# Gram matrices to layer 1's layout: fourteen rectangles from SBUF to SBUF in place of two stores and three loads through DRAM

**Trace summary.** How to read it: one execution, slowest core, us unless ns; L and a number is a source line. 1 busy time by engine, 2 the same in 40 slices (tenths; PEclk the granted TensorE clock), 3 DMA queues, 4 the chain that set the end, 5 groups by cost and what they waited for, 6 DMA issues and landing times.

```text
span 113.5 us, 3341 instructions
## 1 busy us (share of the span) xinstructions
PE 99.7 (88%) x1472; PEld 82.4 (73%) x1472; DVE 66.2 (58%) x104; ACT 56.2 (50%) x70; POOL 60.2 (53%) x66
## 2 busy tenths in 40 slices
PE   4929999999999999499999998599797799993990
PEld 4926788878888788277878897497576686973880
DVE  0039999999999899659997420046415035523023
ACT  4026049988937977860653657046737235210020
POOL 3777777777777777777776777777000000000000
PEclk9996799999999999999999999999999999999589
DMA  1999999996994799992212285422738711541000
GB/s 35 180 341 359 378 311 388 222 330 207 279 381 169 230 389 252 235 312 78 52 48 52 52 124 142 124 58 66 107 84 140 88 32 45 63 93 46 20 0 1
DMA packets 10018, 18.48 MB, mean 163 GB/s; under 512 B 2374, under 2 KB 5110, under 8 KB 9876
## 3 DMA queue, kind: packets, MB, share of 16 engines
q1 hardware_dynamic: 7716, 13.66, 43.7%
q0 software_dynamic: 1856, 3.80, 11.8%
q10 hardware_dynamic: 432, 0.81, 3.3%
HBM read 16.49 MB, written 1.77 MB: 161 GB/s over the span
## 4 chain that ended last, share of the span: by engine, by line
PE 39%; POOL 25%; DMA 20%; issue 10%; DVE 4%; ACT 1%; SPq 0%; DVEq 0%
POOL rows_sb L279 25%; PE bank L298 11%; PE bank L331 9%; PE bank L361 9%; DMA rows_sb<-tbl,ids_sb 7%; DMA gram_dump<-gram_sb 7%; PE bank L376 5%; DMA z<-gram_dump 5%; PE bank L310 3%; DVE gram_sb L485 2%; DMA ids_sb<-ids_rows 2%; PE bank L353 1%; DVE pre_sb L505 1%; DVE pre_sb L507 1%; ACT feat L415 1%
## 5 line engine op out<-in xcount | busy, mean ns | idle before, releaser
L279 POOL DMA_INDIRECT rows_sb<-tbl,ids_sb x58 | 59.3, 1022 | 18.8 <-issue 16.8
L298 PE MATMUL bank<-one_hot,hi 128*128 128x512 f32 (+1 forms) x104 | 42.4, 407 | 2.2 <-DVE lo L464 2.2
L476 DVE TENSOR_SCALAR one_hot<-ids_bc,row_no 128x1024 fp32r<-128x1024 int32 (+1 forms) x52 | 36.6, 746 | 10.7 <-DMA ids_bc<-ids_cols 7.4
L298 PE MATMUL bank<-one_hot,lo 128*128 128x512 f32 (+1 forms) x104 | 40.7, 392 | 0.0
L298 PEld LDWEIGHTS bank<-one_hot,hi 128*128 128x128 f32 x104 | 20.1, 193 | 6.9 <-DVE lo L464 2.9
L298 PEld LDWEIGHTS bank<-one_hot,lo 128*128 128x128 f32 x104 | 20.1, 194 | 3.6
L415 ACT ACTIVATE feat<-bank 128x512 f32<-128x512 f32 (+1 forms) x16 | 17.9, 1135 | 6.7 <-PE bank L310 6.6
L400 ACT ACTIVATE hi<-raw 128x1024 fp32r<-128x1024 f32 (+4 forms) x14 | 13.8, 1018 | 10.3 <-DMA raw<-tbl 10.3
L485 DVE COPY gram_sb<-bank 32x432 f32<-32x432 f32 (+2 forms) x18 | 9.9, 550 | 14.7 <-PE bank L331 14.5
L406 ACT ACTIVATE feat<-bank 128x512 f32<-128x512 f32 (+1 forms) x12 | 13.3, 1232 | 8.3 <-PE bank L298 8.3
L361 PE MATMUL bank<-z,w1p_sb 126*128 126x128 f32 (+1 forms) x96 | 14.3, 305 | 3.3 <-DMA z<-gram_dump 3.3
(11 more groups left out here) (16 smaller groups left out, 25.7 us busy)
## 6 DMA issues: line engine op xcount, KB each, us to landing
raw<-tbl SPq DMA_DIRECT2D x12, 256.0 KB, 6.2
raw<-tbl SPq DMA_DIRECT2D x8, 320.0 KB, 5.4
ids_bc<-ids_cols SPq DMA_DIRECT2D x4, 512.0 KB, 5.5
gram_dump<-gram_sb SPq DMA_DIRECT2D x8, 216.0 KB, 3.9
rows_sb<-tbl,ids_sb POOLq DMA_INDIRECT x58, 5.1
w1p_sb<-w_pairs SPq DMA_DIRECT2D x1, 756.0 KB
ids_bc<-ids_cols ACTq DMA_DIRECT2D x1, 512.0 KB, 6.1
raw<-tbl SPq DMA_DIRECT2D x4, 128.0 KB, 5.2
```

Source lines behind the costliest of these rows:

```text
L279: pool.indirect_dma_start(out=rows_sb[:, q % ROWS_RING, k, :], out_offset=None, in_=tables[GATHERED[s]][:, :], in_offset=bass.IndirectOffs ...
L298: last = pe.matmul(oh_bank[g % 2][e][:, OH_FROM[g]:], lhsT=part[:, g % 2, col:col + D], rhs=one_hots(g, c, e), start=(c == 0 and part is h ...
L476: dve.tensor_scalar(one_hots(g, c, 0, tabs), ids_bc[:, IDS_BASE[g]:IDS_BASE[g + 1]], row_no[CHUNKS[g]][:, c:c + 1], None, ALU.is_equal).th ...
```

**Timings so far.**

| what | value |
|---|---|
| time, median of 3 runs | 117.55 us (115.44 to 119.42) |
| profiled execution, its own time | 115.34 us |
| its span in the trace | 113.5 us |
| PE busy | 99.7 us, 88% of the span |
| chain that ended last, by engine | PE 39%, POOL 25%, DMA 20%, issue 10%, DVE 4% |
| of it, DMA gram_dump<-gram_sb | 7% |
| of it, DMA z<-gram_dump | 5% |
| PE idle ahead of layer 1 (L361), on z<-gram_dump | 3.3 us in 3 waits, the longest 2.0 us |
| granted PE clock, 102.1 to 104.1 us, 104.1 to 105.4 us, 105.4 to 109 us, 109 to 111 us | 1.00, 0.93, 0.55, 1.00 |

**Computes.**

```python
e = stack([tbl_f[ids[:, f]] for f in range(26)], axis=1)        # 512 x 26 x 128
x = concatenate([r_bottom_output[:, None, :], e], axis=1)       # 512 x 27 x 128
z = einsum('bfd,bgd->bfg', x, x)[:, TRIU_I, TRIU_J]             # 512 x 351
h = concatenate([z, r_bottom_output], axis=1)                   # 512 x 479
h = maximum(h @ W_top1 + b_top1, 0)                             # 512 x 512
h = maximum(h @ W_top2 + b_top2, 0)                             # 512 x 256
y = h @ W_top3                                                  # 512 x 1
```

**Patch.** The DRAM buffer and its two stores per tile go away. The pairs are cut into fourteen rectangles of slots by vectors, and one transfer for each copies it from `gram_sb` straight to `z`: one rectangle makes chunk 0, six make chunk 1 and seven chunk 2. Layer 1 of a chunk waits for all the transfers of that chunk. SP issues all fourteen for tiles 0 to 2; for the last tile SP issues the even ones and ACT the odd ones, behind its last copy of Gram matrices and ahead of its share of layer 1's output for tile 2. The rows of the weights follow the new order of pairs.

```diff
--- before.py
+++ after.py
@@ -90,16 +90,21 @@
 
 
 
-K_STEPS = 14
-F_PER_CHUNK = 9
+
+
+
+RECTANGLES = [(0, 0, 9, 13, 14),
+              (1, 9, 4, 13, 14), (1, 0, 6, 6, 7), (1, 0, 3, 3, 3), (1, 0, 2, 1, 2), (1, 3, 2, 4, 2), (1, 13, 3, 16, 4),
+              (2, 13, 7, 20, 7), (2, 6, 6, 7, 6), (2, 13, 2, 14, 2), (2, 16, 3, 17, 3), (2, 20, 3, 23, 4),
+              (2, 20, 2, 21, 2), (2, 23, 3, 24, 3)]
 Z_CHUNKS = 3
-Z_FS = [9, 9, 8]
-Z_ROWS = [n * K_STEPS for n in Z_FS]
+Z_ROWS = [sum(n * m for chunk, _, n, _, m in RECTANGLES if chunk == c) for c in range(Z_CHUNKS)]
+Z_FIRST = [sum(n * m for chunk, _, n, _, m in RECTANGLES[:i] if chunk == RECTANGLES[i][0])
+           for i in range(len(RECTANGLES))]
+Z_DMAS = [sum(chunk == c for chunk, *_ in RECTANGLES) for c in range(Z_CHUNKS)]
 
 
 def program(nc, ids_rows, ids_cols, tables, bottom_t, w1_pairs, w1_bottom, b1, w2, b2, w3, out):
-    dump = nc.dram_tensor("gram_dump", (TILES, SLOTS, F, P), F32, kind="Internal").ap()
-
     ctx = ExitStack()
     with ctx:
         def sb(name, shape, dt=F32):
@@ -160,7 +165,6 @@
         s_gram = sem("s_gram")
         s_gram_dve = sem("s_gram_dve")
         s_gram_act = sem("s_gram_act")
-        s_dump = [[sem(f"s_dump{t}_{h}") for h in range(2)] for t in range(TILES)]
         s_z = [[sem(f"s_z{t}_{c}") for c in range(Z_CHUNKS)] for t in range(TILES)]
         s_l1 = sem("s_l1")
         s_h1_act = sem("s_h1_act")
@@ -209,6 +213,12 @@
             src = gram_bank[u % GRAM_RING][j * SLOTS:(j + 1) * SLOTS, 0:n * F]
             return (src.rearrange("p (n g) -> p g n", g=F),
                     gram_sb[t * SLOTS:(t + 1) * SLOTS, :, first + n * j:first + n * (j + 1)])
+
+        def rectangle(t, i):
+
+            c, row, rows, col, cols = RECTANGLES[i]
+            return (z[Z_FIRST[i]:Z_FIRST[i] + rows * cols, t % 2, c, :],
+                    gram_sb[t * SLOTS + row:t * SLOTS + row + rows, col:col + cols, :])
 
         @block.sync
         def _(sp):
@@ -227,7 +237,7 @@
                         src = tables[f].rearrange("(p c) d -> p c d", c=m)[:, first:end, :]
                         dst = piece(raw, g, h)[:, e, :].rearrange("p (c d) -> p c d", d=D)
                         sp.dma_start(dst, src).then_inc(s_raw[g % 2][h], 16)
-            sp.dma_start(w1p_sb[0:Z_ROWS[0], :, :], w1_pairs).then_inc(s_weights, 16)
+            sp.dma_start(w1p_sb[:, :, :], w1_pairs).then_inc(s_weights, 16)
             sp.dma_start(w1b_sb[:, :], w1_bottom).then_inc(s_weights, 16)
             sp.dma_start(w2_sb[:, :, :], w2).then_inc(s_weights, 16)
             sp.dma_start(w3_bc[:, :], w3.partition_broadcast(P)).then_inc(s_weights, 16)
@@ -237,20 +247,12 @@
 
                 sp.wait_ge(s_gram_dve, FILLS_TO[t + 1])
                 sp.wait_ge(s_gram_act, FILLS_TO[t + 1])
-                for h in range(2):
-                    slots = slice(h * SLOTS // 2, (h + 1) * SLOTS // 2)
-                    src = gram_sb[t * SLOTS + slots.start:t * SLOTS + slots.stop, :, :]
-                    sp.dma_start(dump[t, slots, :, :], src).then_inc(s_dump[t][h], 16)
                 if t >= 2:
 
                     sp.wait_ge(s_l1, N_L1 * (t - 1))
-                for c in range(Z_CHUNKS):
-
-                    if c < 2:
-                        sp.wait_ge(s_dump[t][c], 16)
-                    src = bass.AP(dump.tensor, t * SLOTS * F * P + c * F_PER_CHUNK * (F + 1) * P + P,
-                                  [[(F + 1) * P, Z_FS[c]], [P, K_STEPS], [1, P]])
-                    sp.dma_start(z[0:Z_ROWS[c], t % 2, c, :], src).then_inc(s_z[t][c], 16)
+                for i in range(0, len(RECTANGLES), 2 if t == LAST else 1):
+                    dst, src = rectangle(t, i)
+                    sp.dma_start(dst, src).then_inc(s_z[t][RECTANGLES[i][0]], 16)
 
             sp.wait_ge(s_y, TILES)
             sp.dma_start(out.rearrange("(p t) n -> p (t n)", t=TILES), y_sb[:, :]).then_inc(s_out, 16)
@@ -355,7 +357,7 @@
 
             def layer_1(t, c):
 
-                pe.wait_ge(s_z[t][c], 16)
+                pe.wait_ge(s_z[t][c], 16 * Z_DMAS[c])
                 k = Z_ROWS[c]
                 for n in range(N_L1):
                     product = pe.matmul(l1_ps(t, n), lhsT=w1p_sb[0:k, c, n * P:(n + 1) * P],
@@ -422,6 +424,14 @@
                     src, dst = gram_block(u, j)
                     last = act.activation(dst, src, ACT.Copy)
                 last.then_inc(s_gram_act, 1)
+                if u == FILLS_TO[TILES] - 1:
+
+                    act.wait_ge(s_gram_dve, u + 1)
+                    act.wait_ge(s_gram_act, u + 1)
+                    act.wait_ge(s_l1, N_L1 * (LAST - 1))
+                    for i in range(1, len(RECTANGLES), 2):
+                        dst, src = rectangle(LAST, i)
+                        act.dma_start(dst, src).then_inc(s_z[LAST][RECTANGLES[i][0]], 16)
 
             def layer_1_out(t, c):
                 if c < Z_CHUNKS - 1:
@@ -592,15 +602,14 @@
     n_pairs = F * (F - 1) // 2
 
 
-    w1_pairs = np.zeros((Z_ROWS[0], Z_CHUNKS, H1), w1.dtype)
+    w1_pairs = np.zeros((P, Z_CHUNKS, H1), w1.dtype)
     seen = set()
-    for f in range(F - 1):
-        for k in range(1, K_STEPS + 1):
-            a, b = (f, f + k) if f + k < F else (f + 1, f + k - F)
-            row = pair_row(SLOT_FEATURE[a], SLOT_FEATURE[b])
-            if row not in seen:
-                seen.add(row)
-                w1_pairs[f % F_PER_CHUNK * K_STEPS + k - 1, f // F_PER_CHUNK] = w1[row]
+    for (c, row, rows, col, cols), first in zip(RECTANGLES, Z_FIRST):
+        for at, (a, b) in enumerate((a, b) for a in range(row, row + rows) for b in range(col, col + cols)):
+            pair = frozenset((a, b))
+            if a != b and pair not in seen:
+                seen.add(pair)
+                w1_pairs[first + at, c] = w1[pair_row(SLOT_FEATURE[a], SLOT_FEATURE[b])]
     assert len(seen) == n_pairs
 
     def by_partition(x):
```

**Outcome.** Change in run time: +4.5%.

The changed kernel took 122.16 us in the median of five executions (120.0 to 125.29), the kernel before 115.88 us on the same chip. The ratio is 1.045, with a 95% interval of 1.028 to 1.062: the change is slower. The profile shown here is of an execution of 120.33 us, from a later run of the same kernel.

A forecast was written before the change was run, and what follows sets the result against it. In the last third PE was taken to work almost without a gap, except where layer 1 waits for z. Savings of 1.4 us (tail) and 1.2 us (first tile), about 2.5 us off 117.55, gave 115.0 us, range 112.6 to 118.2.

The forecast's parts named there:

- The size of an issue: Issuing the rectangles on the queues: 0.45 us each, so the last tile's seven issues per queue take 3.2 us.
- Tiles 1 and 2: Layer 1 of the two middle tiles: PE finds z already there, so no cost or gain was counted.
- Tile 0: PE's wait for the first tile's first chunk goes, 1.2 us saved; chunk 2, last of fourteen, comes just in time.
- The last tile: Tail: z lands by about 103 us, not 105.39, but ACT's issues delay layer 2; 0.8 to 2.0 us saved, say 1.4.
- The clock: Tail: PE idles 1.3 us ahead of layer 2, so the slow clock may return and take about 1.2 us.
- The rival: Issues cost 0.75 us, tile 0's chunk 2 comes 2.5 us late, ACT delays layer 2, clock falls: about 120 us; slower 0.15.

**Why the prediction was wrong.**

The kernel got 4.5% slower (interval 2.8 to 6.2%), and 2% faster was forecast, 115.0 us. The main cause is the number of transfers on SP's queue. Each rectangle took about 0.73 us to issue, nearly whatever its size, so SP needed 10.8 us for tile 1's fourteen, and chunk 2 of tiles 0, 1 and 2, the chunk issued last, came 1.95, 2.57 and 2.47 us after PE was ready for it. What shows it best is a pair of kernels with nearly the same bytes, 189 and 180.5 KB a tile. Moved in three transfers they gave 108.21 us; in fourteen, eleven of them single rows of 512 bytes, 122.08 us (on two chips, where the kernel before took 115.99 and 115.55 us). Below, the middle is the stretch from the first issue that moves Gram matrices to the end of the last Gram copy, and the tail is what follows.

- *The size of an issue.* The step that failed is "I estimate 0.45 us for a rectangle, as most are small", from which the forecast added up the time of each queue. It measured 0.73 us in the median. The loads through DRAM had already taken 0.75 us each, and the estimate leaned on the small size of most rectangles, which does not help.
- *Tiles 1 and 2.* The prediction said that they find their z there, and put no cost on them. That held before the change. At 0.45 us an issue it would have held after it too: by an estimate from the trace tile 1's z would have been there at about 89 us, and PE was ready for it at 91.05. At 0.73 us it didn't: from the first of fourteen issues to the landing of the last it took 11.9 us, and SP passes its lateness on to the next tile. With the rectangles in tiles 0 to 2 alone, the middle was as long as in the change, 38.52 us against 32.22 before.
- *Tile 0.* The forecast took off 1.2 us, the wait for chunk 0. That wait went, but a wait of 1.95 us for chunk 2 came in its place.
- *The last tile.* The forecast of 0.8 to 2.0 us saved had the right parts (a shorter way for z, an output that ACT holds back) and the wrong size. ACT's seven issues took 5.8 us, not 3.2, and its output of tile 2's layer 1 came at 108.49. With rectangles in the last tile alone, PE waited 4.53 us for that output and the tail was 2.4 us longer than before. In the whole change PE was held by tile 2's chunk 2 until 105.54 us anyway and then waited only 1.58 us for ACT's output. Its tail was 0.57 us longer than before: PE was idle 1.94 us more in it, but the 61 matmuls took 1.37 us less, at a mean granted clock of 0.98 against 0.89. A slip in the sum is small beside this: three times 1.16 us for layer 1's matmuls of the last tile is 3.5 us and not 3.3, and they took 2.84.
- *The clock.* The prediction allowed 1.2 us for it in the tail. In the change's trace the clock stayed up in the tail (0.98) and fell in the middle, to a mean of 0.60 and 0.59 in the 4 us behind the waits for tiles 0 and 1. The same 896 matmuls kept PE busy 3.49 us longer there. The other 2.81 us of the middle's 6.30 were more idle time.
- *The rival.* The strongest way to slower was stated rightly: an issue as dear as a load's, 0.75 us, chunk 2 late, ACT held, about 120 us. It got a chance of 0.15. Its time came as near as it did partly by luck: it had only tile 0's chunk late, not those of tiles 1 and 2, and it had the clock fall while ACT holds layer 2 back, where the trace shows it up.

The idea itself, one hop in place of two, is worth having. With three copies a tile from SBUF to SBUF (the right number of bytes, but not every pair) PE never waited for z, the tail was 11.31 us in place of 15.35, and the kernel took 108.21 us, where before took 115.99 on that chip. The traces put 4.7 us of this on the path; another 2.2 lie ahead of it, where both kernels do the same. The fourteen issues cost more than this gain. Not tried is a layout that covers all pairs with few rectangles.

The Trainium skill, page "DMA: Bandwidth & Descriptors", section "Issuing engines are not separate DMA queues", says that issuing from several engines only saves the time it takes to issue, "which is usually small relative to the DMA itself". The second half does not fit this case: the issue is 0.73 us of the 1.84 from its start to the landing, and fourteen in a row are 10.8 us.

**What to carry to other kernels.**

Count the transfers on each queue, price each at the issue time that the trace shows for its like, and multiply, before counting bytes or hops. Then hold the last issue plus its landing against the time at which the consumer needs it, for every tile and not only for those that waited before. An issue on a compute engine's own queue also delays that engine's next instruction, so look at what stands behind it.

**What the runs showed of the hardware.**

- The issue time of a transfer within SBUF hardly depends on its size: about 0.59 us in the median for 512 bytes (0.51 to 1.84), 0.73 us in the median for the change's rectangles of 4 to 126 rows of 512 bytes, and 0.79 us for 126 rows where three rectangles made a tile. The eight stores to DRAM before the change, 216 KB each, took 0.37 us in the median to issue (0.31 to 1.85). Why a store is mostly issued faster wasn't tried.
- The first of ACT's issues took 1.27 us, the six behind it 0.67 to 0.81 us.
- After waits of PE of 2 to 4.5 us the granted clock was often near the lower of its two levels (1.2 and 2.4 GHz) for some microseconds, but not always: in the change's trace its mean was 0.60 and 0.59 in the 4 us after waits of 1.95 and 2.57 us, and 1.00 after one of 2.47. The eight matmuls of layer 2 took 3.65 us after a wait of 4.53 us, and 1.99 us after one of 1.58.
